# Graph attention over 8192 entities on eight cores: another cut into segments, and another last transpose

## The diff under test

The segments become 2, 10, 12, 17 and 24 tiles, and the entities come in parts of 24 and 41 tiles (before 39 and 26), the second after the third piece of the mask. VectorE makes the exponents of 1, 0, 3, 4 and 9 tiles of the five segments (before 0, 0, 0, 4 and 13). The guard goes by matmul to 18 tiles instead of 25, to the others by DMA. Seven pairs of tiles instead of six are added up by DMA, into three sums instead of four. The probability ring gets four more pairs of buffers in the last segment. ScalarE makes its Relu three uses ahead instead of two. At the end the denominator is turned before the last tile is weighed, ScalarE evicts the last accumulator instead of VectorE, and the normalization is two wide operations instead of eight small ones. The vectors a and W are loaded and turned with fewer instructions, and GpSimd no longer waits for W before it issues the mask's loads.

```diff
-SEGMENTS = [2, 6, 10, 21, 26]
-ON_ACT = [0.7, 1, 1, 0.8, 0.5]
-LEADS = [1, 4, 2, 5]
-ROW_TILES = [2, 4, 10, 6, 3]
-T_TILES = [0, 39]
-T_AT = [0, 26]
+SEGMENTS = [2, 10, 12, 17, 24]
+ON_ACT = [0.34, 1, 0.67, 0.75, 0.6]
+LEADS = [1, 3, 6, 5]
+ROW_TILES = [2, 3, 4, 3, 6]
+T_TILES = [0, 24]
+T_AT = [0, 20]
 T_BLOCK = 16
-CUTS = [2, 4, 10, 19, 26, 33, 38]
-ENT_AFTER_PIECE = [0, 1]
+CUTS = [18, 23]
+ENT_AFTER_PIECE = [0, 2]
 BANK = 512
 Z_SLOTS = 3
 RING = 8
-RELU_AHEAD = 2
+RELU_AHEAD = 3
 GUARD_STEPS = 4
 BETA_AT = 2
 EVICT_AT = 1
 SUMS_AT = 4
-JOIN_AT = 5
-ENT_SUM_AT = 51
+JOIN_AT = 10
+ENT_SUM_AT = 59
 LAG = 2
-ADDED_PAIRS = [2, 3, 4, 6, 7, 8]
-ACCUMULATORS = 4
+ADDED_PAIRS = [0, 1, 2, 3, 4, 7, 8]
+ACCUMULATORS = 3
+LATE_PAIRS = 4
...
-    PAIR, SLOT, pairs = [], [], 0
+    PAIR, SLOT, BEFORE, pairs = [], [], [], 0
     for s in range(S):
+        ring = RING // 2 + (LATE_PAIRS if s + 1 == S else 0)
+        for i in range(-(-SEGMENTS[s] // 2)):
+            at = (pairs + i) % (RING // 2) if s + 1 < S else (pairs + i) % ring
+            BEFORE.append(max([q for q in range(pairs + i) if SLOT_PAIR[q] == at], default=None) if pairs + i else None)
+            SLOT_PAIR = [at] if pairs + i == 0 else SLOT_PAIR + [at]
         for i in range(SEGMENTS[s]):
             PAIR.append(pairs + i // 2)
-            SLOT.append(PAIR[-1] % (RING // 2) * 2 + i % 2)
+            SLOT.append(SLOT_PAIR[PAIR[-1]] * 2 + i % 2)
         pairs += -(-SEGMENTS[s] // 2)
...
+    FIRST_ADDED_UP = [min(PAIR[k] for k in range(FIRST[s], FIRST[s + 1]) if k not in ADDED) for s in range(S)]
     SUM_BASE = S + 1
-    assert SUM_BASE + 2 * ACCUMULATORS <= FIRST[S - 1]
+    LATE_BASE = SUM_BASE + 2 * ACCUMULATORS
+    assert LATE_BASE + 4 * LATE_PAIRS <= FIRST[S - 1]
...
+        def probs_of(k):
+            if SLOT[k] < RING:
+                return probs[:, SLOT[k]]
+            at = LATE_BASE + 2 * (SLOT[k] - RING)
+            return mask[:, at:at + 2].bitcast(F32).rearrange("p t n -> p (t n)")
...
-            if PAIR[k] >= RING // 2:
-                engine.wait_ge(probs_used, PAIR[k] - RING // 2 + 1)
-                for q in [q for q in ADDED if PAIR[q] == PAIR[k] - RING // 2]:
+            before = BEFORE[PAIR[k]]
+            if before is not None:
+                engine.wait_ge(probs_used, before + 1)
+                for q in [q for q in ADDED if PAIR[q] == before]:
...
-            pool.wait_ge(small_in[0], 16)
+            def sum_tiles(k):
+
+                pool.wait_ge(ent_in[T_PART[k]], 16)
+                before = ent_sb[:, 0:CHUNK, :] if k == CHUNK else ent_parts
+                if k > CHUNK:
+                    pool.wait_ge(ent_added, k // CHUNK - 1)
+                nc.gpsimd.tensor_tensor(ent_parts, before, ent_sb[:, k:k + CHUNK, :], ALU.add).then_inc(ent_added, 1)
+
             for q, (at, end) in enumerate(PIECES):
                 c, i = at // CHUNK, at % CHUNK
                 pool.dma_start(mask[:, at:end, :], adj[c, :, i:i + end - at, :]).then_inc(adj_in[q], 16)
             pool.wait_ge(beta_made, S)
-            sum_tiles()
-
+            ent_tiles_left = list(range(CHUNK, KT, CHUNK))
             for n, k in enumerate(ADDED):
                 pool.wait_ge(probs_made, k + 1)
                 to = p_sums[n % ACCUMULATORS]
                 if n < ACCUMULATORS:
-                    pool.dma_start(to, probs[:, SLOT[k]]).then_inc(den_added[n % ACCUMULATORS], 16)
+                    pool.dma_start(to, probs_of(k)).then_inc(den_added[n % ACCUMULATORS], 16)
                 else:
 
                     pool.wait_ge(den_added[n % ACCUMULATORS], 16 * (n // ACCUMULATORS))
-                    pool.dma_start(to, probs[:, SLOT[k]], accum_op=ALU.add).then_inc(den_added[n % ACCUMULATORS], 16)
+                    pool.dma_start(to, probs_of(k), accum_op=ALU.add).then_inc(den_added[n % ACCUMULATORS], 16)
+                if ent_tiles_left:
+                    sum_tiles(ent_tiles_left.pop(0))
+            for k in ent_tiles_left:
+                sum_tiles(k)
...
             evict_den(S - 1)
+            evict_acc(S - 1)
...
-                        for k in range(KT - LAG, KT):
+                        for k in range(KT - LAG, KT - 1):
                             weigh(k)
+                        wait_slot_free(pe, len(USES) - 1)
+                        turn_den(S - 1, (len(USES) - 1) % Z_SLOTS)
+                        weigh(KT - 1)
...
-                        turn_sums(q, slot)
+                        if q + 1 < S:
+                            turn_den(q, slot)
+                        turn_acc(q, slot)
...
-                if k >= FIRST[S - 1] + JOIN_AT and joins:
+                if k >= FIRST[S - 1] + JOIN_AT and joins and (joins[0][0] is not join_no_edge or k > ENT_SUM_AT):
...
-            dve.wait_ge(weighed, S)
-            dve.wait_ge(sums_turned, S - 1)
-            nc.vector.tensor_copy(acc_sb[:], acc[:]).then_inc(acc_evicted, 1)
...
+            nc.vector.tensor_tensor(y, y, mean_var[:, :, 0:1].broadcast_to([P, RB, F]), ALU.subtract).then_inc(tail_step, 1)
+            tail_steps += 1
             dve.wait_ge(rstd_made, 1)
 
             then(nc.vector.scalar_tensor_tensor(out=stat[:, 2, :], in0=rstd, scalar=-0.5, in1=rstd, op0=ALU.mult, op1=ALU.mult))
             then(nc.vector.tensor_tensor(stat[:, 2, :], stat[:, 2, :], var, ALU.mult))
             then(nc.vector.scalar_tensor_tensor(out=rstd, in0=stat[:, 2, :], scalar=1.5, in1=rstd, op0=ALU.add, op1=ALU.mult))
-            for b in range(RB):
-                ins = nc.vector.tensor_scalar(res[:, b, :], y[:, b, :], mean_var[:, b, 0:1], stat[:, 1, b:b + 1],
-                                              ALU.subtract, ALU.mult)
-            ins.then_inc(res_made, 1)
+            nc.vector.tensor_tensor(res, y, stretch(rstd), ALU.mult).then_inc(res_made, 1)
```

More of the change, by code:

```diff
@@ L135, in build_program @@
         ones_bf = sb_t("ones_bf", [P, P], BF16)
-        w_t = sb_t("w_t", [F, F])
-        a_in = sb_t("a_in", [F, 2])
+        w_t = sb_t("w_t", [P, F])
+        a_in = sb_t("a_in", [P, 1])
         wa_1 = sb_t("wa_1", [P, F])
@@ L205, in build_program @@
         aux = z[:, Z_SLOTS - 1, 0]
-        small_in = [sem(f"small_in{q}") for q in range(3)]
+        small_in = [sem(f"small_in{q}") for q in range(2)]
         x_in = sem("x_in")
@@ L404, in exponential @@
                     wait_probs_free(act, k)
-                    ins = nc.scalar.activation(probs[:, SLOT[k]], scores(slot), ACT.Exp, bias=t_2[:, k:k + 1])
+                    ins = nc.scalar.activation(probs_of(k), scores(slot), ACT.Exp, bias=t_2[:, k:k + 1])
                 else:
                     act.wait_ge(expo_made, NTH[k] + 1)
-                    ins = nc.scalar.activation(probs[:, SLOT[k]], probs[:, SLOT[k]], ACT.Exp, bias=t_col[:, k:k + 1])
+                    ins = nc.scalar.activation(probs_of(k), probs_of(k), ACT.Exp, bias=t_col[:, k:k + 1])
                 ins.then_inc(probs_made, 1)
@@ L443, in keep_sums @@
                                      ).then_inc(sums_kept, 1)
-            for c in range(2):
-                act.dma_start(a_in[:, c:c + 1], a[c * F:(c + 1) * F, :]).then_inc(small_in[1 + c], 16)
+            act.dma_start(a_in[:], a).then_inc(small_in[1], 16)
             nc.scalar.preload_act_table_set("natural_log_exp_and_others")
@@ L491, in _ @@
             pe.wait_ge(pool_consts, 2)
-            pe.transpose(aux[0:F, 0:F], w_in, ident[0:F, 0:F]).then_inc(setup_pe, 1)
+            for c in range(2):
+                mm = pe.matmul(aux[c * F:(c + 1) * F, 0:F], w_in, ident[0:F, 0:F], start=True, stop=True)
+            mm.then_inc(setup_pe, 1)
             pe.wait_ge(w_turned, 1)
+            pe.wait_ge(small_in[1], 16)
             for c in range(2):
-                pe.wait_ge(small_in[1 + c], 16)
-                mm = pe.matmul(aux[:, (c + 1) * F:(c + 2) * F], a_in[:, c:c + 1].broadcast_to([F, P]), w_t[:],
+                mm = pe.matmul(z[:, Z_SLOTS - 1, c, F:2 * F], a_in[c * F:(c + 1) * F, :].broadcast_to([F, P]), w_t[c * F:(c + 1) * F, :],
                                start=True, stop=True)
@@ L580, in weigh @@
                 for half in range(HALVES):
-                    mm = pe.matmul(acc[half * F:(half + 1) * F, :], ent_sb[:, k, :], probs[:, SLOT[k], half_cols(half)],
+                    mm = pe.matmul(acc[half * F:(half + 1) * F, :], ent_sb[:, k, :], probs_of(k)[:, half_cols(half)],
                                    start=(k == FIRST[s]), stop=(k == FIRST[s + 1] - 1), skip_group_check=True)
@@ L596, in add_up @@
                         at = (SLOT[q] % 2 * HALVES + half) * P // 4
-                        mm = pe.matmul(acc_den[at:at + 1, :], ones[:, 0:1], probs[:, SLOT[q], half_cols(half)],
-                                       start=(q < FIRST[s] + 2), stop=True, skip_group_check=True)
+                        mm = pe.matmul(acc_den[at:at + 1, :], ones[:, 0:1], probs_of(q)[:, half_cols(half)],
```

(10 more changed lines are left out.)

## The computation

```python
Wh = x @ W                                  # x: 8192 x 64
We = entity_embs @ W                        # entity_embs: 8192 x 64
scores = (Wh @ a[:64])[:, None] + (We @ a[64:])[None, :]
e = where(scores > 0, scores, 0.2 * scores)
e = where(adj > 0, e, -9e15)                # adj: 8192 x 8192, int32, sparse
h = softmax(e, axis=1) @ entity_embs + x
y = x + elu(h)
out = (y - mean(y)) / sqrt(var(y) + 1e-5)   # per row
```

## The kernel as it stood

| what | before |
|---|---|
| profiled execution, its own time | 205.36 us |
| its span on the slowest core (core 1) | 203.8 us |
| other cores | 201.0 to 203.4 us |
| granted TensorE clock, mean by core | 0.972 to 0.980 |
| PE / ACT / DVE / POOL busy | 155.6 / 133.4 / 129.9 / 32.0 us |
| chain that ended last | PE 56%, DVE 15%, ACT 11%, issue 9%, DMA 5% |
| L744, the code of one tile (DVE) | 481 ns |
| L760, maximum of a pair of tiles (DVE) | 1197 ns |
| L802, exponent of one tile (DVE) | 1280 ns |
| L581, one of the four records of a tile's weighing | 624 ns |
| PE busy from 90 to 120 us | 30.0 of 30 us |

### Profiler output for the unedited kernel

One profiled execution on the slowest core, in us unless ns is written; L12 is line 12 of the kernel. 1 busy time (PEld: TensorE's weight loads), 2 busy tenths in 40 slices (PEclk: granted clock), 3 DMA queues, 4 the chain that ended last, 5 costly groups with the idle time before them and its releaser, 6 DMA issues.

```text
span 203.8 us, 2933 instructions; the slowest of 8 cores (201.0 to 203.8 us)
## 1 busy us (share of the span) xinstructions
PE 155.6 (76%) x808; PEld 40.8 (20%) x808; DVE 129.9 (64%) x262; ACT 133.4 (65%) x143; POOL 32.0 (16%) x52
## 2 busy tenths in 40 slices
PE   1400437398979999779999998999999998999300
PEld 0100312112311221211312212221322222222100
DVE  3048776896799964685967985217198565240684
ACT  2000237368599796698798997697799789873020
POOL 2991000000000000000000000883124135000000
PEclk9999999999999999999999999999999999999965
DMA  2999999999999999999999000000048979930001
GB/s 48 261 174 164 201 228 172 162 190 165 174 168 163 162 187 170 175 175 172 178 169 165 21 0 0 0 14 2 0 170 293 171 151 195 201 62 0 0 2 51
DMA packets 5844, 26.28 MB, mean 129 GB/s; under 512 B 884, under 2 KB 964, under 8 KB 4676
## 3 DMA queue, kind: packets, MB, share of 16 engines
q0 software_dynamic: 4896, 23.33, 63.5%
q1 hardware_dynamic: 772, 2.75, 4.5%
q10 hardware_dynamic: 160, 0.00, 0.0%
HBM read 36.49 MB, written 0.26 MB: 180 GB/s over the span
## 4 chain that ended last, share of the span: by engine, by line
PE 56%; DVE 15%; ACT 11%; issue 9%; DMA 5%; DVEq 1%; SPq 0%; ACTq 0%
PE acc L581 23%; PE z L561 13%; PE acc_den L597 11%; ACT z L398 6%; DMA ent_sb<-ent 5%; PE z L567 4%; ACT probs L408 3%; ACT probs L405 2%; DVE largest L688 2%; DVE t_raw L692 2%; PE z L533 1%; DVE probs L802 1%; DVE t_max L780 1%; DVE largest L760 1%; DVE largest L768 1%
## 5 line engine op out<-in xcount | busy, mean ns | idle before, releaser
L581 PE MATMUL acc<-probs,ent_sb 128*64 128x512 f32 x260 | 68.8, 624 | 0.0
L405 ACT ACTIVATE probs<-z,t 128x1024 f32<-128x1024 f32 x48 | 53.5, 1115 | 16.4 <-PE z L567 9.5
L398 ACT ACTIVATE z<-s_row,t 128x1024 f32<-128x1024 f32 x48 | 53.4, 1116 | 0.4 <-ACT s_row L451 0.2
L561 PE MATMUL z<-mask,score_weights 128*128 128x512 bf16 x130 | 38.9, 396 | 8.0 <-ACT z L398 4.9
L802 DVE SCALAR_TENSOR_TENSOR probs<-s_row,t_neg,z 128x1024 f32<-128x1024 f32 x17 | 21.8, 1280 | 30.8 <-PE z L561 24.4
L744 DVE TENSOR_SCALAR mask<-mask,w_col 128x1024 bf16<-128x1024 bf16 x65 | 28.6, 481 | 4.7 <-DMA mask<-adj 4.2
L760 DVE TENSOR_TENSOR largest<-largest,mask 128x2048 bf16<-128x2048 bf16 (+1 forms) x24 | 28.7, 1197 | 0.6 <-DVE mask L744 0.5
L597 PE MATMUL acc_den<-probs,ones 128*1 128x512 f32 x212 | 28.1, 591 | 0.0
L408 ACT ACTIVATE probs<-probs,t_col 128x1024 f32<-128x1024 f32 x17 | 19.5, 1144 | 4.2 <-DVE probs L802 4.0
L581 PEld LDWEIGHTS acc<-probs,ent_sb 128*64 128x64 f32 x260 | 14.1, 137 | 27.6 <-issue 27.6
L366 POOL TENSOR_TENSOR largest<-ent_sb 128x320 f32<-128x320 f32 x1 | 0.9, 869 | 111.4 <-DVE beta L788 111.4
(11 more groups left out here) (108 smaller groups left out, 97.2 us busy)
## 6 DMA issues: line engine op xcount, KB each, us to landing
mask<-adj POOLq DMA_DIRECT2D x7, 1280.0 KB, 78.2
mask<-probs POOLq DMA_DIRECT2D x12, 512.0 KB, 4.8
mask<-adj POOLq DMA_DIRECT2D x4, 768.0 KB, 45.3
mask<-adj POOLq DMA_DIRECT2D x4, 512.0 KB, 19.4
mask<-adj POOLq DMA_DIRECT2D x6, 256.0 KB, 41.5
ent_sb<-ent SPq DMA_DIRECT2D x1, 1248.0 KB, 11.0
mask<-adj POOLq DMA_DIRECT2D x1, 1024.0 KB, 51.5
ent_sb<-ent SPq DMA_DIRECT2D x1, 832.0 KB, 13.8
```

The costliest lines, as they stand in the source:

```text
L398: nc.scalar.activation(scores(u % Z_SLOTS), s8_row[:], ACT.Relu, bias=t_8[:, k:k + 1]).then_inc(relu_made, 1)
L405: ins = nc.scalar.activation(probs[:, SLOT[k]], scores(slot), ACT.Exp, bias=t_2[:, k:k + 1])
L561: mm = pe.matmul(z[:, slot, half], score_weights[:], mask[:, k, half_cols(half)], start=not BY_ACT[k], stop=True, skip_group_check=True)
L581: mm = pe.matmul(acc[half * F:(half + 1) * F, :], ent_sb[:, k, :], probs[:, SLOT[k], half_cols(half)], start=(k == FIRST[s]), stop=(k == F ...
```

## On the chip

Faster: a run takes 2.2% less time than it did.

| | before | after |
|---|---|---|
| time, median | 207.04 us (204.4 to 208.48, 10 runs) | 201.61 us (200.93 to 202.33, 11 runs) |
| ratio | 1 | 0.978, 95% interval 0.975 to 0.982 |
| profiled execution, its own time | 205.36 us | 201.68 us |
| spans of the cores in it | 201.0 to 203.8 us | 196.9 to 200.1 us |
| PE / ACT / DVE busy, slowest core | 155.6 / 133.4 / 129.9 us | 153.9 / 136.3 / 129.6 us |

The kernel is 5.4 us faster. The executions before the change scatter over 4 us, those after it over 1.4 us, and the profiled one of before is among the shorter ones. So the two traces, which stand for 3.7 us of the gain, can place no more than that. In some executions the cores of one die run behind the others at a lower granted clock; the ratios here leave these executions out, the medians don't.

What follows compares the result with a forecast made beforehand. TensorE was taken to be full and set the pace from 39 to 189 us. Terms 2.5 + 1.5 + 2 + 1 + 1.2 - 2 gave 6.2 us saved, so 199.1 us, range 194.5 to 204.5 us.

Steps and rivals of the forecast that it cites:

- TensorE full from 39 to 189 us: Main stretch of the kernel: TensorE is full and sets the pace, so work and waits it is spared shorten the time.
- Start gives about nothing: Kernel start: entities load some 5 us sooner, but four more codes and two more maxima must be made and loaded first.
- Guard matmuls, 2.5 us: Two short matmuls per tile, 10.6 us in 25 tiles: seven tiles fewer save up to 3.0 us, 2.5 taken.
- Pairs and sums, 1.5 us: Denominator on TensorE, 1.06 us a pair: one pair fewer and one of four sums fewer save 1.5 us.
- Relu, 2 us: Scoring matmuls: Relu three uses ahead removes about half of the 4.9 us they waited for it, 2 us.
- End, 2.2 us: After the last weighing: about 1 us from moving accumulator copy and denominator steps, 1.2 us from one product replacing eight operations.
- Guards, 2 us of more waiting: Third and fourth segments' guards: VectorE's work before them, about 20 us at the fourth, costs 2 us more waiting.
- The other side: TensorE stands 5 us each at third and fourth guard, second segment's guard rows come late: 209.5 us; chance of slower 0.09.

## Afterwards

### Why the prediction was nearly right in its sum, and wrong in several steps

**The measured outcome and its main cause.** The kernel went from 207.0 to 201.6 us, ratio 0.978. Two things carry the gain. The first is the end of the kernel: behind the last weighing the traces show 14.5 us before and 11.7 us after, on every core within 0.1 us, and with the end, the set-up and the late joins alone the kernel took 204.8 us, 2.6 us less than the one before run beside it (95% interval 1.3 to 3.4 us). The second is that ScalarE makes the Relu three uses ahead, counted in uses of the three score buffers in PSUM, which go round: with two uses ahead and all else changed the kernel took 205.8 us, so 4.2 of the 5.4 us are lost (3.5 us by the ratios). The two overlap and are not a sum: in the traces the median core ends the last weighing at 187.0 us before and 187.1 us after, since what the later stages win back is what the start lost.

That lead pays only in a schedule that fits it. On the old segments, with the fourth segment's guard turned two tiles ahead of the segment, the longer Relu lead alone made the kernel slower, 207.9 against 204.8 us by the medians, 206.2 against 205.4 us by the shortest execution of the one and the longest of the other. In the changed kernel that guard is turned six tiles ahead; with two, and all else changed, the kernel took 209.75 us, 8.1 us more than the changed one. The reason is read from the traces: the Relu three uses ahead needs the PSUM buffer that holds the guard's maximum, so ScalarE stands for it (3.17 us on the old segments, 2.02 us on the new ones with the short distance) and copies the guard's row late, and TensorE waits for that row (3.07 and 2.80 us). The Trainium skill ("TensorE: Matmul & The Clock Gate", Architectural detail: the array is 16× 32×32, not 1× 128×128) states that ScalarE and VectorE take their instructions strictly in order. The trace agrees: the exponential behind that Relu, whose scores were ready at about 81.7 us, started at 83.45 us, after it.

**The parts don't add up.** Undoing one part of the change cost 4.2 us (Relu), 2.0 us (seven tiles' guard by matmul again), 6.3 us (segments, leads and entity parts), 6.9 us (added pairs, four sums and late buffers) and 8.1 us (one lead), which is far more than 5.4 us in all. The last three made waits at places where the kernel before had none or shorter ones.

**TensorE full from 39 to 189 us: nearly.** In the kernel before it was busy for 142.3 of these 150 us on the slowest core; the rest is the waiting for the Relu and the guards that the forecast counts in its other terms.

**Start gives about nothing: wrong by 3 us.** The forecast set four codes and two maxima against 5 us from the smaller load of entities. The first guard did come 4.3 us sooner, but the second came 2.9 us later, since VectorE also made an exponent there (1.27 us) and waited 2.6 us for the mask. The time won was spent standing: TensorE waited 8.1 to 8.8 us for the second guard, where it had waited 1.1 us. The first score of the second segment came 3.0 us later. Up to the fourth guard, two tiles further on, the changed kernel was 6.1 us behind; two tiles take about 4.6 us (an estimate from 41.4 us for 18 tiles), so about 1.5 us of the loss were left there.

**Guard matmuls, 2.5 us: about right.** With 25 tiles instead of 18 the kernel took 203.6 us, 2.0 us more by the medians and 1.1 us by the ratios, which is within their noise. The traces show 0.28 us a tile in a stretch in which TensorE is full, so 2.0 us for seven, against the 0.36 us a tile that was taken.

**Pairs and sums, 1.5 us: about right where it could be seen.** On the old segments the new pairs, three sums and the late buffers took 1.2 us off the stage from the fifth guard to the last weighing. On the new ones the reverse edit cost 6.9 us, but through a wait of TensorE for GpSimd's entity sums.

**Relu, 2 us: half the size.** It was booked at half of the 4.9 us of waits; it was worth 4.2 us (3.5 by the ratios). The waits came back in full when it was undone (4.8 us between 88 and 190 us). And the forecast treated it as a gain by itself, which it is not.

**End, 2.2 us: 2.8 us, but not for free.** The eight normalizing operations of 1.87 us became one of 0.69 us, as forecast, with the subtraction in a gap. In the kernel with the end, the set-up and the late joins and entity sums alone the traces show the stage ahead 2.9 us longer, with the joins beside GpSimd's sums at 1.5 instead of 0.69 us each. The Trainium skill ("SBUF — State Buffer", Who interferes with whom) states that a VectorE instruction with two inputs in SBUF contends with a GpSimd instruction that reads SBUF; these two are of that kind, and the trace agrees: beside each other the join went from 0.69 to about 1.5 us and the sum from 1.17 us, its time there with VectorE idle, to between 1.49 and 1.59 us.

**Guards, 2 us of more waiting: the failed step.** The size came near, the place and the reason didn't. From the third guard on, TensorE of core 0 waited 4.6 us at guards (1.14 and 1.83 us at the third, 0.73 at the fourth, 0.94 at the fifth), against 3.4 us before. The forecast gave VectorE's load as the reason. But VectorE was done ahead of time at the third guard on six of eight cores, by up to 1.74 us, and TensorE's wait there was the same 1.14 us on all eight: it is the way of the second part's terms from TensorE to VectorE and back, which cost 1.14 us at the fourth guard before. What came on top is the wait for the guard's row, 1.83 us, behind a Relu on ScalarE, and half clock behind it on five of eight cores. At the fourth guard, "about 20 us of VectorE and 4 us of guard and terms, against some 20 us of TensorE", the turns of the two guards lay 23.4 to 24.6 us apart, and the wait was 0.73 us on five cores and 1.0 to 2.0 us on the others. VectorE did fall behind TensorE by a long way at the second guard, 8 us, for which the forecast booked no wait. And it took the distance between a guard's turn and its segment for a deadline of VectorE alone. That distance is what the new cut bought at the fourth guard, and what the Relu's lead and the guard rows by DMA live on.

**The other side.** It put 5 us of standing at the third and at the fourth guard; that did not come. Guards and guard rows that come late did show themselves in the kernels with the old lead: 2.8 and 3.0 us for the guard's row, 1.8 and 2.9 us for the rows by DMA.

**Why the sum came near.** What was lost at the second and the third guard and not forecast stood against a Relu lead worth about twice its term and an end worth 0.6 us more. That these cancel is luck.

**Open.** The profiled executions differ by 3.7 us, the medians by 5.4 us. The unprofiled executions of before have a median core of some 203 us, the profiled one 201.5 us; where they lose the 2 us no trace shows, and the part of the gain that lies ahead of the last weighing is in them. With the change the spread over executions is 1.4 instead of 4.1 us, and no run tells which part does that. The end, the set-up and the late joins were not tried one by one, nor the entity parts apart from the segments.

### What to carry to other kernels

A head start is worth nothing if the next point where the engines meet is not ready sooner: 4.3 us won at the first guard were spent waiting at the second. A deeper prefetch on an engine that works in order also waits earlier: when a rare use of a shared buffer (here a guard's maximum in one of three PSUM buffers) sits in the ring, check that the work behind it is not what the next stage needs first, and give that rare use more distance before deepening the prefetch. In a tightly fitted schedule a part undone says what the part is worth to its neighbours and not what it brought, so it should be tried on the old schedule too. Compare stages between shared events over all cores: with the change the last two long ones repeated to 0.02 us over the cores, while the spans differed by 3.2 us.

### What the runs showed of the hardware that was not expected

TensorE's clock can fall after rather short waits, and equal cores differ. In the changed kernel waits of 1.14 and 1.83 us, with 4.8 us of work between them, are followed on five of eight cores by a stretch at half, the level of 1.2 GHz: weighings of 1.79 instead of 1.08 us, granted clock 0.67 to 0.88 at 68 to 72 us and 0.69 to 0.90 at 72 to 76 us. Cores 3, 5 and 6 had waits of the same size and no fall; they reached the fourth guard sooner and waited 1.0 to 2.0 us there instead of 0.73, so that part of the loss was made up. In the kernel before, waits of 1.14 and 1.07 to 1.28 us at the fourth guard were followed by no fall on any core. With waits of 1.14 and 2.69 to 3.07 us (the Relu's lead on the old segments) four of eight cores fell. Among those that waited the same 2.69 us, the ones that fell took 45.6 to 45.7 us for the 18 tiles behind the fourth guard and the ones that didn't 42.8 us, so the fall cost 2.8 us. With the short lead in the changed kernel, and a wait of 2.8 to 3.0 us, all eight fell. What sets the moment apart on otherwise equal cores stays open.

VectorE's small work suffers beside GpSimd too. In the kernel with only the end, the set-up and the late joins changed, an addition of 128x32 numbers took VectorE 1.52 us while GpSimd issued an adding DMA and made a sum; in the kernel before, with GpSimd idle, it took 0.21 us.
